# A gated cross-attention block with routed experts: one weight load waits for the first gather

**Profile.** One profiled execution on the slowest core, in us unless ns is written; L12 is line 12 of the kernel. 1 busy time (PEld: TensorE's weight loads), 2 busy tenths in 40 slices (PEclk: granted clock), 3 DMA queues, 4 the chain that ended last, 5 costly groups with the idle time before them and its releaser, 6 DMA issues.

```text
span 433.3 us, 10048 instructions
## 1 busy us (share of the span) xinstructions
PE 407.2 (94%) x2508; PEld 353.3 (82%) x2509; DVE 196.2 (45%) x469; ACT 211.6 (49%) x456; POOL 239.7 (55%) x316
## 2 busy tenths in 40 slices
PE   8989985799999999999999999999999999999990
PEld 8788863578888888888888888888888888888880
DVE  2899988633433343333334333333333343433340
ACT  2788651066635556565533456455535653333330
POOL 2587984117755777778832278557723885222321
PEclk9999975999999999999999999999999999999995
DMA  7953245735330344433340033303330000100010
GB/s 197 353 180 110 98 149 99 111 125 193 144 121 24 123 139 163 166 132 121 121 133 25 24 115 133 121 19 121 138 117 24 28 24 24 31 30 16 24 37 11
DMA packets 29851, 44.02 MB, mean 102 GB/s; under 512 B 8377, under 2 KB 25581, under 8 KB 27791
## 3 DMA queue, kind: packets, MB, share of 16 engines
q1 hardware_dynamic: 22015, 34.44, 24.3%
q0 software_dynamic: 3456, 9.11, 6.5%
q10 hardware_dynamic: 4368, 0.34, 1.1%
HBM read 35.44 MB, written 8.83 MB: 102 GB/s over the span
## 4 chain that ended last, share of the span: by engine, by line
PE 80%; DVE 7%; DMA 5%; ACT 2%; issue 2%; POOL 1%; ACTq 1%; POOLq 0%; DVEq 0%
PE pa L1205 23%; PE pg L1205 23%; PE py L1223 22%; PE ph L1215 7%; DVE x_all L824 2%; DMA residual_rows<-gate 2%; PE px L1190 2%; DMA gates_in<-in_g_ffn 2%; DVE bn L833 2%; PE ps_o L1126 1%; DVE masked L805 1%; DMA x_sorted<-residual_rows,idx_gather 1%; DMA out<-out_tile,idx_now 1%; DVE neg_max L810 1%; ACT staging L598 0%
## 5 line engine op out<-in xcount | busy, mean ns | idle before, releaser
L521 POOL TENSOR_TENSOR w_lo<-staging,w_hi x84 | 105.7, 1287 | 6.7 <-ACT w_hi L735 4.1
L989 DVE TENSOR_TENSOR ht_lo<-ph,ht_hi 128x512 fp32r<-128x512 f32 x70 | 48.4, 692 | 133.7 <-ACT ht_hi L707 133.7
L707 ACT CAST ht_hi<-ph 128x512 fp32r<-128x512 f32 x70 | 41.1, 587 | 118.8 <-PE ph L1215 85.4
L1223 PE MATMUL py<-w_hi,ht_hi 128*128 x272 | 78.7, 289 | 0.0
L1223 PE MATMUL py<-w_lo,ht_hi 128*128 x272 | 75.9, 279 | 0.0
L1223 PE MATMUL py<-w_hi,ht_lo 128*128 x272 | 75.8, 279 | 0.0
L510 POOL DMA_INDIRECT out<-out_tile,idx_now x34 | 34.6, 1019 | 73.3 <-DVE out_tile L997 73.0
L1205 PE MATMUL pa<-w_hi,xt_hi 128*128 (+1 forms) x140 | 58.2, 416 | 0.4 <-ACT xt_hi L674 0.3
L477 POOL DMA_INDIRECT x_sorted<-residual_rows,idx_now x34 | 35.6, 1048 | 38.7 <-ACT residual L695 21.1
L1205 PE MATMUL pa<-w_lo,xt_hi 128*128 (+1 forms) x140 | 55.6, 397 | 0.0
L1205 PE MATMUL pg<-w_hi,xt_hi 128*128 (+1 forms) x140 | 55.5, 396 | 0.0
(11 more groups left out here) (202 smaller groups left out, 645.6 us busy)
## 6 DMA issues: line engine op xcount, KB each, us to landing
staging<-in_L_ffn_w SPq DMA_DIRECT2D x24, 1024.0 KB
residual_rows<-x_all SPq DMA_DIRECT2D x8, 516.0 KB, 4.1
x_all<-in_x SPq DMA_DIRECT2D x8, 512.0 KB, 10.1
x_sorted<-residual_rows,idx_now POOLq DMA_INDIRECT x34
out<-out_tile,idx_now POOLq DMA_INDIRECT x34, 2.5
w_in<-in_L_xattn_W SPq DMA_DIRECT2D x2, 256.0 KB, 4.6
ctx_in<-in_ctx SPq DMA_DIRECT2D x1, 308.0 KB
mask_in<-in_fside_1xSxS ACTq DMA_DIRECT2D x1, 308.0 KB, 11.5
```

What stands on the lines that cost most here:

```text
L521: lo = nc.gpsimd.tensor_tensor(out=w_lo[:, bass.ds(dst + q * QW, QW)], in0=staging[:, bass.ds(src + q * QW, QW)], in1=w_hi[:, bass.ds(dst ...
L707: nc.scalar.copy(ht_hi[:, j], ph[j][:]).then_inc(hhi_ready[j], 1)
L989: nc.vector.tensor_tensor(out=ht_lo[:, j], in0=ph[j][:], in1=ht_hi[:, j].bitcast(FP32), op=ALU.subtract).then_inc(hlo_ready[j], 1)
L1223: last = mm(into[:, 0:D], ht[:, j, c * P:(c + 1) * P], w[:, bass.ds(slot + (DC * PW + (j * HC + c) * D), D)], start=j == 0 and n == 0, sto ...
```

**Starting point.**

| what | before |
|---|---|
| time, median of 3 runs | 435.07 us (434.46 to 436.21) |
| span of the profiled execution | 433.3 us |
| TensorE matmuls busy | 407.2 us (94%) |
| TensorE weight loads busy | 353.3 us (82%) |
| GpSimd busy | 239.7 us (55%) |
| ScalarE busy | 211.6 us (49%) |
| VectorE busy | 196.2 us (45%) |
| moved by DMA | 44.02 MB, mean 102 GB/s |

**Task.**

```python
def _L0_ffn_ref(hidden_states, router_w, router_b, w1, w2):
    x = hidden_states.reshape(-1, d)
    route = jax.nn.softmax(x @ router_w + router_b, axis=1)
    max_prob = jnp.max(route, axis=1, keepdims=True)
    max_ind = jnp.argmax(route, axis=1)
    for e in range(num_experts):
        a, g = jnp.split(x @ w1[e], 2, axis=1)          # 256 -> 2 x 1024
        y = jax.nn.silu(a) * g @ w2[e]                  # 1024 -> 256
        out = jnp.where((max_ind == e)[:, None], y, out)
    return (out * max_prob).reshape(b, s, d)

x = x + jnp.tanh(g_xattn[0]) * _L0_xattn_ref(_layernorm(x, axis=-1), ctx, ctx, mask, W1, b1, W2, b2)
x = x + jnp.tanh(g_ffn[0]) * _L0_ffn_ref(_layernorm(x, axis=-1), router_w, router_b, w1, w2)
```

**Patch.** SyncE's loop over the weight pieces gets one more wait. For `p == PIECES`, the first piece of the second expert, it waits until `gathered` is 16, that is until the first gather has landed. Before, this load was issued right behind SyncE's two stores of gates. The wait of the next piece, for the second gather, stays.

```diff
             for p in range(PIECES, E * PIECES):
                 e, k = divmod(p, PIECES)
+                if p == PIECES:
+                    sp.wait_ge(gathered, 16)
                 if p == PIECES + 1:
                     sp.wait_ge(gathered, 32)
                 sp.wait_ge(w_ready, p + 1 - PIECES)
```

**Outcome.** The edit saved 0.71% of the run time.

| what | before | after |
|---|---|---|
| time, median of 6 runs each, taken together | 434.87 us (434.23 to 436.21) | 432.42 us (430.38 to 432.94) |
| ratio after / before | | 0.9929, 95% interval 0.9900 to 0.9958 |
| span of the profiled execution | 433.3 us | 431.1 us |
| DMA traffic from 72 to 84 us (mean) | 94 GB/s | 23 GB/s |

The kernel is faster by 0.56% by the medians and by 0.71% by the ratio (0.42% to 1.00%). The two traces differ by 2.2 us, 0.5%, and the stretch of the change holds nearly all of it. This is the chain of waits of the changed kernel; its columns are start us, us, what. The lines after the transpose are later tiles.

The account below looks back on a forecast made before the run. The prediction took the start of the expert stage (gates, gather, transpose of tile 0) as the bound. Gates up to 2.2 us and gather up to a microsecond, capped at 2.4, became about 2 us: 433.0 us, range 432.2 to 434.9.

Parts of the forecast that it names:

- The gates can give back at most 2.2 us: Start of the expert stage: the first gather also needs its index, written by 79.32, limiting the gates' gain to about 2.2 us.
- The piece shares the engines with the first gather too: First gather of expert rows, 3.75 us before: without the 1 MB piece beside it, it may lose up to a microsecond.
- TensorE's filler matmuls cap the whole at 2.4 us: Before the transpose of tile 0 at 87.27: filler matmuls end at 84.89, so at most 2.4 us are gained in all.
- The shift reaches the end nearly whole: From the transpose of tile 0 to the end: TensorE is 90% busy or more, so the shift should arrive nearly whole.
- the later load costs nothing but perhaps some of the second gather's time: Piece starts when the first gather lands, well before first use, costing nothing itself; the second gather now runs beside it.
- So about 2 us, 433.0, most likely within half a per cent: Whole kernel: about 2 us gained, 433.0 us; chances 0.40 faster by over 0.5%, 0.55 within 0.5%, 0.05 slower.

**Why the prediction was right in its cause and wrong in its size.**

The main cause of the measured outcome is the store of the gates. The first gather of expert rows may not be issued before the gates have landed in HBM, and the first weight piece of the second expert, issued right behind two of the four gate stores, kept the same DMA engines busy. With the piece held back until the gather had landed, the last gate store took 7.22 us in place of 9.15, the gather was issued at 80.75 in place of 82.55, and every later step of the chain, to the end of the span, came about 2.2 us earlier. Over all eight traces the last gate store took 7.25 to 9.15 us in the three in which weights moved beside it and 5.6 to 7.22 in the five in which none did. Point by point:

- *The gates can give back at most 2.2 us, as the index of the gather is the next to be waited for.* Right: they gave back 1.93 us, and landed 0.2 us behind the index. The proof that it is the gates and not lateness: with the piece issued 15 us earlier than before instead of later, out of the gates' way, the gates took 6.3 us and the kernel 431.62 us, ratio 0.9964 (0.9936 to 0.9993).
- *The piece shares the engines with the first gather too, which may become up to a microsecond shorter.* The sharing was wrong and the size too much: 3.75 became 3.40 us. In the kernel before the piece moved its last packets before 83.5 us, and the gather's first packet left after 84.5, so their packets never met; what shortened the gather by 0.35 us stays open. With the piece issued at the landing of the gates, so that it moved at 475 and 377 GB/s while the gather was being issued, the rows were read 3.24 us after that issue, against 3.17 to 3.23 in three traces with no weights in flight.
- *TensorE's filler matmuls cap the whole at 2.4 us.* The cap was nearly reached: the transpose moved by 2.14 us, by 2.26 counted from the write of the gates. In two later traces, of the change and of the piece issued earlier, it stood right behind the filler, 13.2 us after that write. The filler is not the whole of this floor: in the later trace of the change VectorE finished a part of the next list (`col_hot`) at 80.25 us, the product that waits for it started at 80.29, and the filler behind that at 82.07.
- *The shift reaches the end nearly whole, and the later load costs nothing but perhaps some of the second gather's time.* Right: 2.14 us at the first transpose, 2.16 us at the first block of the second layer, 2.2 us in the span. The second gather landed after 3.4 us beside the piece, against 2.8 to 2.9 in three traces with no weights beside it. That cost nothing: ScalarE read its rows 3.60 us after its issue, as before (3.61), and TensorE transposed them at 91.92, 1.2 us after they were normalised.
- *So about 2 us, 433.0, most likely within half a per cent.* This is the step that failed. The cap was 2.4 us and the traces show 2.2; the sum was taken down to 2, 0.48%, with no term for the difference. Half a per cent is 2.2 us here, so this small discount put the larger chance on the wrong side of it. Measured were 2.45 us between the medians, 0.56%, and 0.71% by the ratio. The mis-sized term is this total. The lower end of the interval, 0.42%, does still hold a gain of 0.48%.

Luck probably had a part in the size: the first six runs of the unchanged kernel all took 434.23 us or more, and only 6 of its 35 later runs did; why is not known.

A second weakness does not show in the first result but does in later runs: the prediction took the 9.15 us of one trace for a property of the kernel. Profiled again, the unchanged kernel stored its last gates in 7.25 us and the changed one in 5.6. The saving of the store was nearly the same, 1.65 us, but the gates had been only 0.25 us behind the index, so the transpose moved by 0.25 us. Timed again over 12 runs the change gave a ratio of 0.9967 (0.9935 to 0.9999). Among runs with a mean granted clock of 0.979 or more (in the traces this clock differs ahead of the gates, where nothing was changed), the unchanged kernel took 431.97 us in the median and a kernel that left half of the piece where it was 431.78. The change took 430.55, a kernel that issued the piece at the landing of the gates 430.38, and the one that issued it earlier 430.41. This grouping was made after the runs, and the groups have 3 to 17 of them. What the change is worth is thus about the time by which the gates come after the index, 0.25 and 2.15 us in the two traces of the unchanged kernel. Why the same store took 7.25 us in one execution and 9.15 in another stays open, and so does the part of the first 0.71% beyond the 2.2 us that the traces account for.

The Trainium skill, in "DMA: Bandwidth & Descriptors", section "Queues, rings and completion order", says that every DMA engine takes turns between the queues that have work for it, packet by packet. The traces fit that, though they do not show the turns of a single engine: between 77.25 and 77.5 us ScalarE's queue moved its last 4 gate packets and SyncE's queue 4 packets of the piece, and without the piece the last gates moved between 76.25 and 76.5.

**What to carry to other kernels.**

A store of thousands of tiny pieces that something waits for should have the DMA engines to itself: here it landed 1.6 to 1.9 us later, in two pairs of traces, with a large load issued right behind part of it. An indirect gather of full rows beside the same load landed some 0.5 us later, and nobody waited for it. Two transfers with overlapping times need not meet: look at when their packets move. Look for the second wait before summing: the gather waited for the gates and for the index, and only the time by which the gates came later could be gained. Count a stretch from an event inside it, not from the start of the span, when an earlier part wanders by more than the effect.

**What the runs showed of the hardware.**

- The landing of the gates came long after their last packet: at least 3.2 us in the first trace of the change, and at least 4.0 us before it, where 8 KB packets of the piece were still moving. In the later pair it was at least 76.5 - 74.25 = 2.2 us with no weights in flight and at least 80.11 - 76.5 = 3.6 us with them. So about half of the 1.93 us, and most of the later 1.65, were lost after the last gate had left. The Trainium skill, in the same section of "DMA: Bandwidth & Descriptors", says that the semaphore's increment is written only after all earlier writes of that engine, those of other queues too; the longer wait beside the piece agrees with that, but no run here tests it alone.
- A gather of 128 rows landed 3.3 to 3.5 us after its issue where a 1 MB load moved beside it (the second gather in three traces of the change), and after 2.8 to 2.9 us in three traces where none did. A load that was through before the rows moved did not slow it: 3.24 us from issue to the first read of its rows, against 3.17 to 3.23 without.
- The write of the gates started at 70.14 to 73.19 us in eight executions. The earliest is the one whose granted clock was 1.00 (2.4 GHz) from 62 to 64 us; in the seven others it was 0.50 (1.2 GHz) there. Both came out of a like gap: from 56 to 58 us the matmuls were busy for 0.82 us in the earliest and for 0.80 us in the trace of the unchanged kernel beside it, whose clock fell. The two latest, 72.94 and 73.19, are those in which the granted clock also fell to 0.50 around 13 to 16 us, after a microsecond in which the matmuls were busy for 0.31 and 0.05 us; others had that gap, 0.24 and 0.29 us, and kept 1.00.
